# An adaLN block with attention and eight experts on one core: where the eighth gate/up piece and its products stand in the order of TensorE and VectorE

**Trace summary.** One profiled execution on the slowest core, in us unless ns is written; L12 is line 12 of the kernel. 1 busy time (PEld: TensorE's weight loads), 2 busy tenths in 40 slices (PEclk: granted clock), 3 DMA queues, 4 the chain that ended last, 5 costly groups with the idle time before them and its releaser, 6 DMA issues.

```text
span 1390.8 us, 28541 instructions
## 1 busy us (share of the span) xinstructions
PE 1304.6 (94%) x10124; PEld 834.3 (60%) x10124; DVE 942.8 (68%) x1811; ACT 617.1 (44%) x1133; POOL 307.3 (22%) x389
## 2 busy tenths in 40 slices
PE   5779999999999999889999999999999999999997
PEld 3336666666666666565566656556566656665555
DVE  4467777777777777766666666766666676666677
ACT  4466666666666666443233323332333333333321
POOL 4244444444444444340000000000000000000332
PEclk9579999999999999999999999999999999999999
DMA  6322222222222232001000100100010002000233
GB/s 195 103 66 66 66 66 67 64 64 64 64 64 64 64 96 71 13 9 46 1 0 0 45 0 0 45 0 0 0 45 0 0 0 90 0 0 1 76 90 91
DMA packets 81519, 62.57 MB, mean 45 GB/s; under 512 B 7072, under 2 KB 75584, under 8 KB 81472
## 3 DMA queue, kind: packets, MB, share of 16 engines
q1 hardware_dynamic: 81472, 61.95, 16.6%
HBM read 44.99 MB, written 16.81 MB: 44 GB/s over the span
## 4 chain that ended last, share of the span: by engine, by line
PE 77%; issue 8%; ACT 5%; DVE 5%; POOL 3%; DMA 1%; SPq 1%; ACTq 0%; DVEq 0%; POOLq 0%
PE bank L1106 72%; PE bank L1212 3%; ACT prob L592 2%; PE bank L1174 2%; POOL hl L478 1%; DVE mx L915 1%; ACT xn L549 1%; PE bank L1193 1%; DVE sg_e L884 1%; DVE tq L925 1%; ACT th_e L572 1%; DVE hf_e L889 0%; POOL at L461 0%; POOL proj L498 0%; POOL rs L451 0%
## 5 line engine op out<-in xcount | busy, mean ns | idle before, releaser
L1106 PE MATMUL bank<-h2h,gu_h 128*128 (+2 forms) x1280 | 431.4, 337 | 2.8 <-issue 1.0
L1106 PE MATMUL bank<-h2h,gu_l 128*128 (+2 forms) x1280 | 430.6, 336 | 0.0
L1106 PE MATMUL bank<-h2l,gu_h 128*128 (+2 forms) x1280 | 430.6, 336 | 0.0
L1106 PE MATMUL bank<-dn_h,qst 128*128 128x256 f16 x768 | 209.4, 273 | 0.9 <-issue 0.9
L1106 PE MATMUL bank<-dn_h,kst 128*128 128x256 f16 x768 | 209.4, 273 | 0.0
L1106 PE MATMUL bank<-dn_l,qst 128*128 128x256 f16 x768 | 209.4, 273 | 0.0
L1037 DVE SCALAR_TENSOR_TENSOR prob<-prob,bank 128x512 f32<-128x512 f32 x192 | 131.4, 684 | 113.7 <-ACT prob L724 113.5
L724 ACT ACTIVATE prob<-bank 128x512 f32<-128x512 f32 x192 | 113.5, 591 | 196.0 <-PE bank L1106 195.6
L1106 PEld LDWEIGHTS bank<-h2h,gu_h 128*128 128x128 f16 x1280 | 125.0, 98 | 101.8 <-issue 20.2
L1106 PEld LDWEIGHTS bank<-h2h,gu_l 128*128 128x128 f16 x1280 | 125.2, 98 | 96.4
L522 POOL TENSOR_TENSOR vx<-acc,at 128x512 f32<-128x512 f32 x14 | 17.9, 1302 | 718.7 <-DVE acc L1028 718.7
(11 more groups left out here) (141 smaller groups left out, 2007.2 us busy)
## 6 DMA issues: line engine op xcount, KB each, us to landing
qst<-q_scratch SPq DMA_DIRECT2D x96, 64.0 KB, 2.9
kst<-k_scratch SPq DMA_DIRECT2D x96, 64.0 KB, 3.1
xa<-in_x SPq DMA_DIRECT2D x16, 256.0 KB, 3.9
staged<-in_gate_t SPq DMA_DIRECT2D x8, 512.0 KB, 3.9
staged<-in_up_t SPq DMA_DIRECT2D x8, 512.0 KB, 5.1
staged<-in_down_t SPq DMA_DIRECT2D x8, 512.0 KB, 5.7
xr<-in_x SPq DMA_DIRECT2D x16, 256.0 KB, 2.7
residual<-xr SPq DMA_DIRECT2D x16, 256.0 KB, 3.1
```

Source lines behind the costliest of these rows:

```text
L1106: mm = pe.matmul(dst, w, a, start=(i == 0), stop=(i == len(terms) - 1))
```

**Timings so far.**

- time, median of 3 runs: 1390.42 us (1389.8 to 1390.69)
- profiled execution: 1392.47 us, span 1390.8 us
- TensorE matmuls busy: 1304.6 us, 94% of the span
- VectorE busy: 942.8 us, 68%
- ScalarE busy: 617.1 us, 44%
- GpSimd busy: 307.3 us, 22%
- mean granted TensorE clock: 0.981 of full speed

**Task.**

```python
mod = (silu(c) @ wmod).reshape(16, 6, 1, 256)
sa, ca, ga, sb, cb, gb = (mod[:, i] for i in range(6))   # ga, gb kept at least 0.25 from zero
h = layernorm(x) * (1 + ca) + sa
x = x + ga * attention(h, w_qkv, b_qkv, w_o, b_o)         # softmax(q k^T / 4) v, 16 heads of 16
h = layernorm(x) * (1 + cb) + sb
probs = softmax(h @ router_w.T)
w = top_p_weights(probs, 0.9)
for e in range(8):
    out = out + w[:, e:e+1] * ((silu(h @ gate_w[e].T) * (h @ up_w[e].T)) @ down_w[e].T)
x = x + gb * out
```

**Change tried.** On TensorE `gate_up_piece(7)` moves from behind the fifth pair of transposed scores to behind the second group of weighted values. On VectorE the two products of this piece move from ahead of the first block transpose to behind it. The orders of ScalarE, GpSimd and the DMA queue stay.

```diff
@@ VectorE, iteration
                 if c.real:
+                    turned(0)
                     gated_piece(c, a, 7)
-                    turned(0)
                 else:
                     early_share(c, a, 0)
@@ TensorE, iteration
                 weighted_values(0)
                 scores_transposed(3)
                 scores_transposed(4)
-                gate_up_piece(7)
                 scores_transposed(5)
                 weighted_values(1)
+                gate_up_piece(7)
                 ln2_transposed()
                 scores_transposed(6)
                 weighted_values(2)
```

**Forecast.** The prediction took TensorE to be nearly filled around the change, with no work added or removed. Batches 2 to 15 would each lose 0.67 us, 14 times that is 9.4 us, and 1390.4 + 9.4 = 1399.8 us, between 1396 and 1403.5.

**Effect.** Change in run time: +0.59%.

The changed kernel took 1397.99 us (median of 5 runs, 1396.09 to 1400.52) against 1390.42 us: slower by 7.6 us, inside the forecast range. The means of these runs and of five runs of the kernel before have a ratio of 1.0059, with a 95% interval of 1.0044 to 1.0075; the two medians alone give 1.0054.

A forecast was written before the change was run, and what follows sets the result against it.

The forecast's parts named there:

- The wait of 0.95 us for the block transpose goes, and two take its place, of 1.0 and 0.7 us: TensorE, stage one: 0.95 us ahead of the third weighted-value group goes; 1.0 us before the sixth scores, 0.7 before that group come.
- Everything behind moves by 0.65 to 0.7 us per batch, 14 times: Modulated activations, second half of expert's down product, router, next batch's scores: about 0.67 us later in batches 2 to 15, 9.4 us.
- the way from the fourth exponential to the tanh: ScalarE and TensorE: exponential ends 336.26, sixth scores start 336.35, second group ends 337.7, piece hands over 339.25, tanh 339.3.
- Nothing later gives it back: Later in the batch: waits hang on TensorE's own results and move along, so the 0.65 to 0.7 us stays lost.
- The third group is late because the tanh of the piece stands ahead of the sixth exponential on ScalarE: ScalarE's fixed order: tanh moves 338.04 to 339.3, sixth exponential 338.31 to 339.55, so third group starts 340.7, not 340.01.
- The rival by which only the wait of 0.95 us goes, 14 times, and the time is 1377 us: TensorE: scores not held long, sixth exponential not late; 13.3 us saved; chance of faster by over 0.2% was 0.07.

**Why the prediction was right, and where its account was short.**

The main cause of the measured 7.6 us: on TensorE the eighth gate/up piece had lain, with its 1.41 us of matmuls, over the time in which ScalarE makes the fourth exponential. Moved behind the second group of weighted values it leaves TensorE idle there for 0.90 us. The piece then starts 2.3 us later in each batch (5.91 us behind the start of the first exponential instead of 3.62), its tanh 1.1 us later (7.43 instead of 6.31), and the down product of the second early expert, which needs its results, 0.58 us later (10.19 instead of 9.61). With six of its twelve matmuls put back into that wait, and nothing else changed, the kernel took 1389.19 us, a ratio to the kernel before of 0.9993 (0.9983 to 1.0003): the loss was gone. With all twelve back in their old place and only VectorE's order changed it took 1387.23 us; against that kernel TensorE's move costs 0.75 us per batch (a period of 35.60 against 34.85 us), of which the half piece gave back 0.66.

- *The wait of 0.95 us for the block transpose goes, and two take its place, of 1.0 and 0.7 us.* Right: the trace has 0.90 and 0.71 us, the first for the fourth exponential, the second for the sixth. In the longer part of the trace, ten batches, TensorE's waits around the change grew from 11.7 to 18.1 us.
- *Everything behind moves by 0.65 to 0.7 us per batch, 14 times.* The direction was right, the size a little too large: the period grew by 0.58 us (490.34 to 498.45 us over 14 periods). The term that was mis-sized is the way from the fourth exponential to the tanh. Set on the clock of the batch that the forecast was worked out on, which starts at 331.73, the sixth pair of scores started at 336.31 (336.35 was forecast), the tanh at 339.16 (339.3) and the third group at 340.59 (340.7). The forecast was 0.04 us too late at the scores, 0.14 us at the tanh, by the second group, the piece and its hand-over, and 0.11 us at the third group. Taken as 0.67 us per batch it was 0.09 us above the 0.58 us measured, and 14 times that is the 1.3 us between the 9.4 us forecast and the 8.1 us that the batches lost.
- *Nothing later gives it back.* Right: the two waits later in the batch, for the low half of the activations and for the maxima, were 7.8 and 5.4 us in ten batches before, and 7.9 and 5.3 us after.
- *The third group is late because the tanh of the piece stands ahead of the sixth exponential on ScalarE.* As a description of that wait this holds: ScalarE stood idle for 1.01 us ahead of the tanh while the scores for the exponential behind it were done. The Trainium skill says the same of the queue: on its page "Perfetto Trace Analysis", section "Tensor Engine Instruction (MATMUL, LD_WEIGHTS)", the execution queues of ScalarE, VectorE and GpSimd are called strictly first in, first out, and this trace agrees: for 1.01 us an exponential whose scores were done stayed behind a tanh whose input wasn't. As an account of the loss it was short, and here the prediction missed a path. With the exponential put ahead of the tanh, the third group no longer waited, and the kernel still took 1397.86 us: the 0.70 us came back ahead of the down product, which waits for the piece's own results and for the modulated activations that ScalarE makes behind the piece's high half. The two paths, over the third group and over the piece's results, had ended at nearly the same time: in the changed kernel the modulated activations end 0.11 us ahead of the down product, and where they or the piece's results held it, the distance was the same 0.11 us. So clearing one path gave nothing. The piece's lateness was the cost, and the order on ScalarE only the place where it was first seen.
- *The rival by which only the wait of 0.95 us goes, 14 times, and the time is 1377 us.* It took the sixth pair of scores to be hardly held by the fourth exponential; the hold was 0.90 us. The 13.3 us weren't to be had even with TensorE's order left alone. With only VectorE's order changed the kernel took 1387.23 us, a ratio of 0.9976 (0.9961 to 0.9991): the wait of 0.95 us for the transpose went, 0.40 us for the sixth exponential and 0.30 us ahead of the down product came, and 0.17 us per batch was left. With only TensorE's order changed it took 1406.25 us (1.0114, 1.0097 to 1.0131), 1.10 us more per batch. So the change was a small gain on VectorE under a larger loss on TensorE, and the two don't simply add up, since the loss made the transpose wait that the gain removes longer (1.25 us).

**What to carry to other kernels.**

A step that waits for nothing is worth most where its engine would otherwise wait; here its 1.41 us of matmuls had covered 0.90 us of waiting. Before you move such a step, ask which wait it covers now, and set that against the wait you see. A wait in the trace is worth only what the next releaser leaves of it; here 0.17 us of 0.95, since an exponential and then what stands behind the piece were the next to come. And where several results of one late step are needed, put the step itself earlier: with half of it earlier, 0.66 us per batch came back, while clearing the first wait that shows only moved the same 0.7 us two steps on.

**What the runs showed of the hardware that was not expected.**

The two profiled executions differ by 6.0 us (1392.47 and 1398.43), 2.1 us less than the 8.1 us that the 14 batches lost. Of these 2.1 us, 0.45 lies ahead of the first router exponential (99.58 against 99.13), and 1.67 in one stretch of the drain batch, which begins behind 1.76 us of idle time on TensorE in both. In the kernel before, the granted clock fell shortly after it; the first row is the stretch of the down products and the router in the kernel before, the second the same work in the changed kernel (us, busy time and count of PE, PEld, DVE, ACT and POOL, then the granted clock):

```profile
609.70:614.30 4.60, 4.56 (x35) 3.51 (x36) 0.71 (x2) 0.73 (x2) 0.00 (x0) 0.63 0.00 0
```

```profile
617.40:620.40 3.00, 2.99 (x36) 2.69 (x36) 0.81 (x2) 0.70 (x2) 0.00 (x0) 1.00 0.00 0
```

From one matmul to the next it was 0.11 us ahead of the fall and 0.21 us behind it in the timeline, so TensorE went from its upper level (2.4 GHz) to its lower one (1.2 GHz); the mean of 0.63 is a mixture of the two, with 0.50 from 611.0 to 613.5. It cost 1.67 us there, in one execution. The profiled executions of the five other kernels of this case had the same gap (1.76 or 1.77 us) and lost no such time: from the last router exponential but one to the last they took 23.88 to 23.91 us, the kernel before 25.56. The Trainium skill, "TensorE: Matmul & The Clock Gate", section "What's actually happening", names these two levels, and the doubled spacing agrees. For a change of some microseconds this means that the difference of two profiled spans can be off by that much; the periods of the batches, and the repeated runs, are the better measure.
